# Attention with mixture of experts: the attention stage written out, and another split of work in the mixing stage

## What was changed

The loop of the attention stage is written out on all engines, for 64 items; row maxima and loads for items beyond the last are left out. GpSimd clears the lists at item 1, loads w1 and w3 at item 2, and loads and widens four pieces of w2 per item from item 3. In the mixing stage ACT writes the high fp16 half from PSUM, DVE subtracts the low half, GpSimd divides the last four chunks and writes lists in batches after each. There are three ps_w banks instead of two, routing groups of 7, 7, 7, 6 and 5 tiles instead of 8, 8, 8, 4 and 4, comparisons of routing in BF16, and token numbers are copied once by GpSimd. The wait for the stored halves moves to the next stage's SyncE.

```diff
@@ attend
-    U = 2 * NCH
+    U = NI
+    SET = 2 * NCH
@@ GpSimd
-            body(0, True)
-            widen()
-            clear_lists(nc, pool, d, B * NS, zero, vacant, filled, cleared)
-            for which, (name, shared) in enumerate((("w1T", "sw1T"), ("w3T", "sw3T"))):
-                pool.dma_start(w13[:, which, :, 0:E * INTER], d[name]).then_inc(w13_loaded, 16)
-                pool.dma_start(w13[:, which, :, E * INTER:WIDTH], d[shared]).then_inc(w13_loaded, 16)
+            EACH = 4
+            for i in range(NI):
+                stage_values(i)
+                if i == 1:
+                    clear_lists(nc, pool, d, B * NS, zero, vacant, filled, cleared)
+                if i == 2:
+                    for which, (name, shared) in enumerate((("w1T", "sw1T"), ("w3T", "sw3T"))):
+                        pool.dma_start(w13[:, which, :, 0:E * INTER], d[name]).then_inc(w13_loaded, 16)
+                        pool.dma_start(w13[:, which, :, E * INTER:WIDTH], d[shared]).then_inc(w13_loaded, 16)
+                if 3 <= i and (i - 3) * EACH < len(pieces):
+                    for q in range((i - 3) * EACH, min((i - 2) * EACH, len(pieces))):
+                        load_w2(q)
+                        if q:
+                            convert(q - 1)
+                    if q == len(pieces) - 1:
+                        convert(q)
+                if i >= SET:
+                    normalize(i // SET - 1, i % SET)
             pool.wait_ge(w13_loaded, 64)
-            if BODIES > 1:
-                with pool.Fori(1, BODIES) as n:
-                    body(n, False)
@@ PE
             def maxima(i, rr, n, g, sides):
+                if i >= NI:
+                    if i == NI and g == SHIFT_AT and FIRST in sides:
+                        turn_shift(i, rr)
+                    return
@@ PE, ACT, DVE and SyncE alike
-            per_body(pe, BODIES, body)
+            for i in range(NI):
+                for s in range(NS):
...
@@ routing
-GROUPS = ((0, 8), (8, 8), (16, 8), (24, 4), (28, 4))
+GROUPS = ((0, 7), (7, 7), (14, 7), (21, 6), (27, 5))
-    rt["gt"], rt["eq"] = sb("gt", [P, G, E, E]), sb("eq", [P, G, E, E])
+    rt["gt"], rt["eq"], rt["first"] = sb("gt", [P, G, E, E], BF16), sb("eq", [P, G, E, E], BF16), sb("first", [P, E, E], BF16)
@@ mix
+    NW = 3
+    LISTED_AFTER = (4, 7, 14, 22)
@@ mix, PE
-                    if front >= 2:
-                        pe.wait_ge(summed, front - 1)
+                    if front >= NW:
+                        pe.wait_ge(summed, front - NW + 1)
@@ mix, ACT
+                if back is not None:
+                    i, s = back // SUB % 2, back % SUB
+                    if s == 0 and back >= 2 * SUB:
+                        act.wait_ge(halves_stored[i], back // SUB // 2 * 16)
+                    nc.scalar.copy(halves[i][:, 0, :, s * P:(s + 1) * P],
+                                   ps_x[back % 2][:, :].rearrange("p (k t) -> p k t", t=P)).then_inc(high_ready, 1)
@@ mix, DVE
-                    nc.vector.tensor_copy(halves[i][:, 0, :, s * P:(s + 1) * P], x1T[back % 2][:, :, :])\
-                        .then_inc(high_ready, 1)
+                    dve.wait_ge(high_ready, back + 1)
+                    nc.vector.tensor_tensor(halves[i][:, 1, :, s * P:(s + 1) * P], x1T[back % 2][:, :, :],
+                                            halves[i][:, 0, :, s * P:(s + 1) * P], ALU.subtract).then_inc(low_ready, 1)
@@ mix, GpSimd
-            for t in range(NT):
...
-                nc.gpsimd.tensor_tensor(halves[i][:, 1, :, s * P:(s + 1) * P], x1T[t % 2][:, :, :],
-                                        halves[i][:, 0, :, s * P:(s + 1) * P], ALU.subtract).then_inc(low_ready, 1)
-                if s == 1 and RAW_FROM <= chunk + 1 < NT // SUB:
-                    divide(chunk + 1)
-
-                while done < len(lists) and done < t - 14:
-                    g, u = lists[done]
+            route_tokens(nc, pool, rt, NT)
+            for chunk, until in zip(range(RAW_FROM, NT // SUB), LISTED_AFTER):
+                divide(chunk)
+                for g, u in lists[done:until]:
                     route_lists(nc, pool, rt, d, g, (u,))
-                    done += 1
+                done = until
             keep["lists_left"] = lists[done:]
```

More of the change, by code:

```diff
@@ L392, in body @@
[L392 to L401, removed]
@@ L403, in _ @@
-            per_body(sp, BODIES, body)
-            store(NI - 1, (NI - 1) % 2)
+            load_k(0)
+            load_q(0)
+            load_q(1)
+            shift(0)
+            for i in range(NI):
+                if i:
+                    store(i - 1)
+                sp.wait_ge(scores_ready, i * BLOCKS + LOAD_AT * REP)
+                if i + 2 < NI:
+                    load_q(i + 2)
+                if i % NCH == 1 and i // NCH + 1 < B * NKV:
+                    load_k(i // NCH + 1)
+                if i + 1 < NI:
+                    shift(i + 1)
@@ L420, in _, with stage_values @@
             pool.wait_ge(preset, 6)
[L422 to L431, removed]
+            def stage_values(i):
+                if i >= 2:
+                    pool.wait_ge(probs_used, (i - 1) * NS)
+                b, g = i // (NKV * NCH), (i // NCH) % NKV
+                nc.gpsimd.tensor_copy(vs[i % 2][:, :, 0:HD], v_all[:, b * NS:(b + 1) * NS, g * HD:(g + 1) * HD])\
+                    .then_inc(v_staged, 1)
             def normalize(m, r):
@@ L462, in normalize @@
                         pool.nop(nofuse=True)
[L464 to L481, removed]
@@ L483, in _, with load_w2 @@
-            body(0, True)
-            widen()
-            clear_lists(nc, pool, d, B * NS, zero, vacant, filled, cleared)
-            for which, (name, shared) in enumerate((("w1T", "sw1T"), ("w3T", "sw3T"))):
-                pool.dma_start(w13[:, which, :, 0:E * INTER], d[name]).then_inc(w13_loaded, 16)
-                pool.dma_start(w13[:, which, :, E * INTER:WIDTH], d[shared]).then_inc(w13_loaded, 16)
+            pieces = [(e, m) for e in range(NE) for m in range(len(MI))]
+            def load_w2(q):
+                e, m = pieces[q]
+                at, n = MI[m]
+                if q >= 2:
+                    pool.wait_ge(w2_wide, q - 1)
+                src = d["w2T"][e * INTER + at:e * INTER + at + n, :] if e < E else d["sw2T"][at:at + n, :]
+                pool.dma_start(w2b[q % 2][0:n, :], src).then_inc(w2_loaded[q % 2], 16)
@@ new lines, in convert @@
+            def convert(q):
+                e, m = pieces[q]
+                n = MI[m][1]
+                pool.wait_ge(w2_loaded[q % 2], 16 * (q // 2 + 1))
+                nc.gpsimd.tensor_copy(w2[0:n, m, e, :], w2b[q % 2][0:n, :]).then_inc(w2_wide, 1)
+            EACH = 4
[16 more added lines that the diff above has]
+                    normalize(i // SET - 1, i % SET)
@@ L509, in entry_free @@
                     i, at = i - 1, at + ENTRIES
-                if isinstance(i, int) and i < 0:
+                if i < 0:
                     return
                 if at == SHIFT_AT:
-                    if isinstance(i, int) and i == 0:
+                    if i == 0:
                         entry_free(i, r, at)
@@ L547, in maxima @@
             def maxima(i, rr, n, g, sides):
-                if g == SHIFT_AT and FIRST in sides and not (isinstance(i, int) and i == 0):
+                if i >= NI:
+                    if i == NI and g == SHIFT_AT and FIRST in sides:
+                        turn_shift(i, rr)
+                    return
+                if g == SHIFT_AT and FIRST in sides and i > 0:
                     turn_shift(i, rr)
                 max_scores(i, rr, n, g, sides)
[L552 to L556, removed]
             def scores(n, r, s, x, first):
@@ L562, in scores @@
                     pe.wait_ge(shift_loaded[r % NQ], (n * U // NQ + r // NQ + 1) * 2 * NSHIFT * 16)
-                if not (first and q < RING):
-                    pe.wait_ge(probs_ready, n * U * BLOCKS + before(q) + 1)
+                if q >= RING:
+                    pe.wait_ge(probs_ready, q - RING + 1)
                 rows = slice(side * SIDE, side * SIDE + ROWS)
@@ L575, in weigh @@
                             pe.wait_ge(v_staged, i + 1)
-                            if not (isinstance(i, int) and i == 0):
+                            if i:
                                 pe.wait_ge(out_copied, i)
@@ L589, in _ @@
                 maxima(1, 1, 0, g, SIDES)
[L591 to L609, removed]
-            per_body(pe, BODIES, body)
+            for i in range(NI):
+                for s in range(NS):
+                    groups = list(stream(i, s))
+                    if s >= LAG:
+                        wi, ws = i, s - LAG
+                    else:
+                        wi, ws = i - 1, s - LAG + NS
+                    parts = ((0, 1), ()) if ws == NS - 1 else ((0,), (1,))
+                    for h in range(2):
+                        item, g = groups[h]
```

(72 more changed lines are left out.)

68 lines of the change are left out of this document (31 added, 37 removed).

## What the kernel has to compute

```python
# x: (2, 2048, 512); 32 heads of 16, 8 key/value heads; 8 experts, top 2, one shared expert, inner width 352
q, k, v = rope(x @ wq), rope(x @ wk), x @ wv
weights = softmax(einsum('bhtd,bhsd->bhts', q, k) / sqrt(16), axis=-1)
attn = einsum('bhts,bhsd->bhtd', weights, v).reshape(B, T, C) @ wo
x1 = layernorm(x + attn)
scores = sqrt(softplus(x1 @ gate_w.T))
idx = top_k(scores + gate_b, 2)          # the weight of an expert is its score
y = sum_e cw[:, e] * ((silu(x1 @ w1[e].T) * (x1 @ w3[e].T)) @ w2[e].T) + shared(x1)
out = layernorm(x1 + y)
```

## Where the time went without the edit

| | |
|---|---|
| time, median of 3 | 3741.18 us (3741.15 to 3758.58) |
| profiled execution, its own time | 3764.81 us |
| span of the profile | 3763.3 us |
| PE busy | 3524.9 us (94%) |
| DVE busy | 3098.8 us (82%) |
| ACT busy | 2580.6 us (69%) |
| GpSimd (POOL) busy | 587.1 us (16%) |
| mean granted PE clock | 0.955 |

### Its profile

The page is one execution under the profiler, slowest core; times in us unless marked ns, Lnnn a source line. Parts: engine busy times, 40 slices in busy tenths (PEclk is TensorE's granted clock), DMA queues, the critical chain, the costliest instruction groups (busy, mean ns, idle before and its releaser), DMA issues. The chain is left out here.

```text
span 3763.3 us, 87902 instructions
## 1 busy us (share of the span) xinstructions
PE 3524.9 (94%) x29416; PEld 1598.5 (42%) x29417; DVE 3098.8 (82%) x3375; ACT 2580.6 (69%) x4849; POOL 587.1 (16%) x685
## 2 busy tenths in 40 slices
PE   8949998999999999999999999999999897699988
PEld 5613332333333333333333333333333354488854
DVE  4558997999999989999999999999999767344446
ACT  2207886888888878888888888888888634244332
POOL 3310014001001000100000010001001035466630
PEclk9958998999999989999999999999999998899999
DMA  4520015102001010101111010111102253466666
GB/s 133 151 63 20 19 37 204 23 14 57 23 17 51 20 24 18 55 14 26 38 33 23 20 55 14 23 35 41 23 15 61 64 203 107 124 119 116 117 144 186
DMA packets 120762, 238.28 MB, mean 63 GB/s; under 512 B 29696, under 2 KB 33216, under 8 KB 117152
## 3 DMA queue, kind: packets, MB, share of 16 engines
q1 hardware_dynamic: 72640, 118.46, 11.7%
q0 software_dynamic: 37936, 90.98, 10.5%
q10 hardware_dynamic: 9744, 23.07, 1.7%
HBM read 137.68 MB, written 93.65 MB: 61 GB/s over the span
## 5 line engine op out<-in xcount | busy, mean ns | idle before, releaser
L649 DVE TENSOR_REDUCE blockmax<-ps_m 128x2 f32<-128x1024 f32 x2088 | 2547.6, 1225 | 174.9 <-PE ps_m L534 151.1
L634 ACT ACTIVATE probs<-ps_s 128x512 f32<-128x512 f32 x4096 | 2223.7, 596 | 498.6 <-PE ps_s L566 440.5
L534 PE MATMUL ps_m<-kT,qT 48*128 48x512 f32 x4176 | 1545.2, 463 | 52.0 <-DMA qT<-scratch_q_parts 33.6
L566 PE MATMUL ps_s<-qT,kT 50*128 50x512 f32 x4096 | 1549.4, 454 | 43.1 <-ACT probs L634 22.8
L580 PE MATMUL ps_o<-probs,vs 128*32 128x256 f32 x16384 | 1316.3, 396 | 13.9 <-issue 13.9
L566 PEld LDWEIGHTS ps_s<-qT,kT 50*128 50x128 f32 x4096 | 633.7, 188 | 903.6 <-ACT probs L634 841.8
L534 PEld LDWEIGHTS ps_m<-kT,qT 48*128 48x128 f32 x4176 | 621.4, 190 | 93.0 <-DVE blockmax L649 56.8
L580 PEld LDWEIGHTS ps_o<-probs,vs 128*32 128x32 f32 x16384 | 331.8, 108 | 766.9 <-issue 397.4
L428 POOL COPY vs<-v_all 128x256 f32 (+1 forms) x64 | 25.5, 399 | 2258.4 <-PE ps_o L580 2230.1
L1568 DVE TENSOR_TENSOR moe_hid<-ps_mu,moe_gated 128x256 f32<-128x256 f32 (+1 forms) x120 | 50.4, 420 | 142.9 <-PE ps_mu L1458 142.9
L1023 PE MATMUL ps_w<-wo,attnT 128*128 128x512 f32 x256 | 128.0, 648 | 32.3 <-issue 18.4
(11 more groups left out here) (199 smaller groups left out, 2309.8 us busy)
## 6 DMA issues: line engine op xcount, KB each, us to landing
qT<-scratch_q_parts SPq DMA_DIRECT2D x396, 64.0 KB, 2.1
scratch_q_parts<-stage SPq DMA_DIRECT2D x32, 512.0 KB, 6.2
kT<-scratch_k_parts SPq DMA_DIRECT2D x102, 128.0 KB, 4.4
scratch_total<-zero POOLq DMA_DIRECT2D x34, 256.0 KB, 6.8
xt<-in_xT SPq DMA_DIRECT2D x8, 1024.0 KB, 5.2
scratch_attnT<-result SPq DMA_DIRECT2D x256, 32.0 KB
attnT<-scratch_attnT SPq DMA_DIRECT2D x8, 1024.0 KB, 6.5
x<-in_x SPq DMA_DIRECT2D x32, 256.0 KB, 2.7
```

The costliest lines, as they stand in the source:

```text
L534: last = nc.tensor.matmul(ps[:, side, :], qT[r][rows, u * P:(u + 1) * P], kT[kr][rows, kb * CH:(kb + 1) * CH], start=True, stop=True)
L566: nc.tensor.matmul(ps_s[q % RING][:, :], kT[r // NCH % 2][rows, s * P:(s + 1) * P], qT[r % NQ][rows, x // 2 * CH:(x // 2 + 1) * CH], start ...
L634: nc.scalar.activation(probs[s % NR][:, j * CH:(j + 1) * CH], ps_s[q % RING][:, :], ACT.Exp).then_inc(probs_ready, 1)
L649: nc.vector.reduce_max(blockmax[rr % 2][:, :, u, kb], ps[:, :, :], AX.X).then_inc(max_scores_read, 1)
```

## Timing with the edit

Run time went down by 2.7%.

The kernel after takes 3654.39 us (median of 4, 3650.93 to 3665.44); the kernel before took 3749.88 us (median of 4, 3741.15 to 3776.18). The ratio is 0.9734, 95% interval 0.9703 to 0.9765.

The account below looks back on a forecast made before the run. The prediction took PE and DVE to set attention's pace, 40.8 us per item. Gains of 62 (25 + 6 x 6.2), 3, 17 and 12 us sum to 94, taking 3741 to about 3648 us, range 3615 to 3690.

Parts of the forecast that it names:

- The weights: Attention stage, GpSimd: three items take 147.5 us instead of 122.3 while weights load and lists clear in one go; 25 us lost.
- The jumps of the loop: Attention stage: the item at each of six later loop turns takes 47.2 us instead of 40.8; writing out saves 6 x 6.2 us.
- The forecast's worry: Attention stage: clearing the lists at item 1 and loading weights at item 2 may delay loads of queries by a few us.
- The end of the stage: Attention's last item: without maxima for an item that does not exist, only ACT's exponentials remain, about 3 us shorter.
- Mixing: Mixing stage: moving GpSimd's subtraction to DVE shortens DVE's shift, 22 us in sum; less added DVE work, 17 us taken.
- The third ps_w bank: Mixing stage: a third ps_w bank lets PE run ahead; counted within mixing's 17 us, with no size of its own.
- The lists: After mixing: ten fewer of the 30 list writes of 1.26 us are left before the gather PE awaits; 12 us.
- The way to slower: Attention stage: long written-out code pays the turn's 6 us at each of 64 items, about 4030 us; slower given 0.03.

## Looking back

### Why the prediction was right, and where it was not

The forecast was 3648 us, the time is 3654.39 us, and the gain of 95.5 us is nearly the 94 us of the sum. The main cause is the attention stage. With the new attention stage alone in the old kernel, the time fell from 3767.89 to 3671.83 us; it is the disturbances of an otherwise steady beat of 40.8 us per item that went.

The closeness of the two sums is in part luck. The parts that the forecast named (25, 37, 3, 17 and 12 us) come to 95.9 us in the two traces, and another 18.2 us that it did not name bring the traces' difference to 114.1. The measured gain is near 94 us because the four runs of before that it is taken from, with a median of 3749.88 us, were faster than the profiled one of 3764.81 us; sixteen later runs of before had medians of 3767.89 and 3769.87 us.

- **The weights, forecast 25 us, right in size.** The forecast said that GpSimd loads and widens the FFN weights and clears the lists in one go and stages no values meanwhile. Three items took 147.5 us and now take 122.3. With the same work spread over the first body and the loops kept, they took 122.9 us and the kernel 3742.47 us instead of 3767.89. The late values were the largest part and not all of it: PE stood 13.95 us for them, and 2.99 us before that for a transfer beside the clearing of the lists, and after both stops it worked for 8 to 10 us at the lower clock.
- **The jumps of the loop, forecast 6 x 6.2 us = 37, right in size.** Six items were 35.8 us too long in all, 6.0 each. (The row that the forecast read, 47.2 us instead of 40.8, gives 6.4; 6.2 was put in the sum without a row.) I had read only the long item and not what is in it: PE stands still for 2.91 us at the first jump and 2.7 to 3.0 at the others, and then the granted clock is 0.50 for 6 to 9 us, once for 30. That second part, about half of the cost, follows from the pause and not from the jump itself. With PE alone written out the six items lost 22.6 of the 35.8 us; the rest belongs to the jumps of the other engines, at which PE still waited 1.0 to 1.3 us for ACT and behind half of which the clock fell again.
- **Not in the sum: 14.4 us of the traces' 50.2 in the later items.** One item behind the second jump took 50.0 us, since the lower clock lasted until 1337 us (9.2 us); another such item stood behind the fourth jump in the kernel with spread weights, none in the kernels without PE's jump. Why the clock stayed low so long there is open. The loop's items were also some 0.1 us longer than the written-out ones (5 us over the stage). The trace of before showed the item of 50.0 us, and the sum left it out.
- **Not in the sum: 4.3 us at the start.** The third copy of the values came at 337.6 us before and 333.2 after. This is not a gain of the change: the mark lies anywhere from 332.8 to 348.5 us in the eight profiles, and it is later where the clock rose later. The forecast's worry that clearing and loading at items 1 and 2 delay the queries by a few us did not come true: at a mean granted clock of 0.60 from 228 to 330 us the mark was at 337.6 us without and 338.1 us with the early loading, and at 0.66 at 332.8 and 333.2 us.
- **The end of the stage, forecast 3 us, measured 7.4 us.** The last item without row maxima is shorter by more than the exponentials' surplus that I had counted; which part of it does this was not tried.
- **Mixing, forecast 17 us, measured 13.4 us, and the step was wrong.** I took DVE's shift of 855 ns, which takes 160 ns alone, for time on the path, and GpSimd's subtraction for its cause. The shift is long beside that subtraction, but it does not set the time: the step from tile to tile was 4.77 us with the long shift and is 4.77 us with the short one, since PE fills it. The stage lost its time at four tiles, where PE waited 18.4 us in all for GpSimd to divide a chunk's last rows, and then worked at the lower clock: those four steps came to 41.7 us and now to 20.8. With the division held back in the new kernel, and nothing else changed, the stretch went from 195.0 to 210.1 us and the time to 3671.17 us. With GpSimd subtracting every tile and the division two tiles earlier, the stretch was 187.6 us; with the division in its old place 207.8 us. So the move of the subtraction, with the batches of list writes that came with it, did not help mixing but cost it about 7 us (195.0 against 187.6), and of the 20.9 us won at the four tiles 10.2 went again in the other 27 steps; the rest of the stretch was 2.7 us shorter. I had quoted 32.3 us of waits of PE before ps_w; its row said "issue 18.4 us", in four waits of up to 5.8 us, and that was the part to follow. That 17 came out near 13.4 is luck for one more reason: 22 us for the shift less 0.3 us of added DVE work at each of 32 tiles is 12.4 and not 17.
- **The third ps_w bank, named as a help: not tried by itself.** With it and the late division the stretch was as long as before, so it did not cover for the division. The routing groups and the BF16 comparisons were not tried by themselves either.
- **The lists, forecast 12 us, measured 14.1 us, right.** Ten fewer writes of 1.27 us stand between the last list positions and the load of the lists, and PE's wait for the first gathered tile fell from 27.2 to 13.9 us. In the kernels with 30 writes left at the end of mixing the same stretch was 28.1 to 29.8 us, with 20 left it was 15.8. The ten writes are gone from there because GpSimd, free of the subtraction, writes them earlier; fewer writes with GpSimd still subtracting were not tried.
- **The way to slower, 6 us at each of 64 items, did not happen.** The forecast feared that long written-out code pays the cost of a jump at every item. Its items take 40.8 us on average (57 in 2325.6 us); straight code costs nothing extra here.

### What to carry to other kernels

In a stage with a steady beat, take the beat from one engine's repeated instruction and look for the items that miss it: here the loading of the weights, six jumps and one item behind a jump held 70 of the 114 us between the traces, while PE's share of busy time only went from 94 to 95%. Before a long instruction is charged with time, compare the step from tile to tile with and without it; if PE's waits are few and long, look at what stands ahead of each of them in the order of the engine that releases it, also where the trace names no releaser. A small job that another engine needs at a fixed time, such as a division or a copy of values, must not stand in order behind work that waits for something else.

### What the runs showed of the hardware

- A jump back of the loop cost a pause of PE, with nothing to wait for, of 2.68 to 3.04 us at each of six jumps, 2.91 us at the first. In the kernel with PE alone written out DVE still stood for 1.83 us with nothing to wait for, and ACT for 2.06 us, which the trace puts down to PE's scores. The Trainium skill, page "Advanced Engine Details and Errata", section "Control Flow Timing", gives about 51 ns for a branch and 108 ns for a compare and branch, far less than the pause, so the branch itself is not what costs here. PE issues 768 matmuls and weight loads per item (3088 and 3080 in 326 us, eight items, of the trace of after), so a body of eight items is at least 6144 instructions, and by that estimate the target of a jump back has to be fetched again. The pause would agree with that, but no run here varied the length of the body.
- Written-out code of 64 items had no such pause: the items of after took 40.8 us on average.
- A short stop of PE can be followed by a longer stretch at the lower level of the granted clock with PE fully busy. At a jump 2.7 to 3.0 us were followed by 6 to 9 us at 0.50 (1.2 GHz), once by some 30 us; this doubles the cost, 6.0 us for the 2.9. In the kernel with PE alone written out, waits of 1.05 to 1.34 us were followed by 3 to 4 us at 0.50, and three waits of about 1.0 us by none. In mixing a wait of 5.76 us was followed by eight matmuls in 6.61 us instead of 3.68.
- When the clock rises first, at the start of the attention stage, differs from profile to profile: the third copy of the values came at 332.8 us in one, with a mean granted clock of 0.66 from 228 to 330 us, and at 348.5 us in another, with 0.50 until about 335 us. Two kernels with the very same attention stage had 333.2 and 348.5 us, 15.3 us apart.
- DVE's shift, one number per row, took 1.00 us when it was issued 0.16 us after GpSimd's 1.15 us subtraction had begun, and ended with it; issued ahead of the subtraction it took 0.16 us. The rows of the kernel before:

```profile
3009.80 1.15 POOL L1134 TENSOR_TENSOR halves<-x1T,halves 128x512 f16<-128x512 f32 x1 [23.70 <-DVE halves L1103]
...
3009.96 1.00 DVE L1109 SCALAR_TENSOR_TENSOR shift<-meanvar,rstd 128x1 f32<-128x1 f32 x1
```

This agrees with the Trainium skill, page "SBUF — State Buffer", section "Who interferes with whom": a DVE instruction with two inputs in SBUF contends with a GpSimd instruction that reads SBUF, and the shared ports are an exclusive lock. On the kernel's time it had no effect that the steps of 4.77 us show.
